# Cutting VectorE's side operations beside the indirect gathers into pieces of 256 to 400 elements

## The edit

The product of an edge-weight chunk becomes four of 256 elements; the comparison and the reduce of the counts become three each (384, 256 and 256 elements); each one-hot of 512 elements becomes two of 256; the comparison and the product of the chunk places become four each of 400 elements. The semaphore increment sits on the last piece. The reduce of the edge weights (1024 elements) and that of the chunk places (1600) stay whole.

```diff
--- before.py
+++ after.py
@@ -55,6 +55,11 @@
 EW_P, EW_C = 125, 16
 EW_N = E // EW_P
 EW_CHUNKS = EW_N // EW_C
+
+
+EW_PIECE = 4
+CNT_PIECES = ((0, 3), (3, 5), (5, 7))
+KC_PIECE = 8
 
 PB = 8
 PLACES = ET // PB
@@ -1129,7 +1134,10 @@
 
             def ew_chunk(c, q, turn):
                 dve.wait_ge(s_ewl[q], 32 * (turn + 1))
-                link(V.tensor_tensor(za[:, q, 0, :, :], za[:, q, 0, :, :], za[:, q, 1, :, :], ALU.mult))
+                for d in range(0, EW_C, EW_PIECE):
+                    to = za[:, q, 0, d:d + EW_PIECE, :]
+                    ins = V.tensor_tensor(to, to, za[:, q, 1, d:d + EW_PIECE, :], ALU.mult)
+                link(ins)
                 link(V.tensor_reduce(ew_r[:], za[:, q, 0, :, :], AX.X, ALU.add))
                 V.tensor_copy(ew_t[:, bass.ds(c * EW_C, EW_C)], ew_r[:]).then_inc(s_ewc, 1)
 
@@ -1142,8 +1150,13 @@
                     ew_chunk(i * 2 + u // 16, u // 16, i)
                 if u % 16 == 13:
                     h = i * 2 + u // 16
-                    link(V.tensor_scalar(hs_eq, hs_row, srow[0:TB, bass.ds(h, 1)], None, ALU.is_equal))
-                    V.tensor_reduce(cnt[:, bass.ds(h, 1), :].rearrange("p h b -> p (h b)"), hs_eq, AX.X, ALU.add)
+                    for b0, b1 in CNT_PIECES:
+                        ins = V.tensor_scalar(hs_eq[:, b0:b1, :], hs_row[:, b0:b1, :], srow[0:TB, bass.ds(h, 1)],
+                                              None, ALU.is_equal)
+                    link(ins)
+                    for b0, b1 in CNT_PIECES:
+                        V.tensor_reduce(cnt[:, bass.ds(h, 1), b0:b1].rearrange("p h b -> p (h b)"),
+                                        hs_eq[:, b0:b1, :], AX.X, ALU.add)
 
             lead_in(PASS_L0, rel, w_l)
             gather_pass(PASS_L0, 0, SORT_AT, X, D, rel, w_l, b_i)
@@ -1281,17 +1294,25 @@
 
             def places(j, q):
 
-                at = bass.ds(j * B4, B4)
-                row = irow[:].rearrange("p (k c) -> p k c", k=1).broadcast_to((P, B4, P))
+                row = irow[:].rearrange("p (k c) -> p k c", k=1).broadcast_to((P, 2, P))
                 for t, to, done in ((hi_f, hi_m, s_hi), (lo_f, lo_m, s_lo)):
-                    V.tensor_tensor(to[:, q], row, lanes(t[:, at], P, P), ALU.is_equal).then_inc(done, 1)
+                    for k in range(0, B4, 2):
+                        ins = V.tensor_tensor(to[:, q, k:k + 2], row, lanes(t[:, bass.ds(j * B4 + k, 2)], P, P),
+                                              ALU.is_equal)
+                    ins.then_inc(done, 1)
 
             def chunk_places(v):
 
                 def over(t):
-                    return t[:, bass.ds(v, 1), :].broadcast_to((P, KC, HB))
-                link(V.tensor_tensor(above, lanes(ccol[:], P, HB), over(starts), ALU.is_ge))
-                link(V.tensor_tensor(above, above, over(jump), ALU.mult))
+                    return t[:, bass.ds(v, 1), :].broadcast_to((P, KC_PIECE, HB))
+
+                def pieces(op):
+                    for k in range(0, KC, KC_PIECE):
+                        ins = op(slice(k, k + KC_PIECE))
+                    return ins
+                link(pieces(lambda at: V.tensor_tensor(above[:, at], lanes(ccol[:, at], P, HB), over(starts),
+                                                       ALU.is_ge)))
+                link(pieces(lambda at: V.tensor_tensor(above[:, at], above[:, at], over(jump), ALU.mult)))
                 link(V.tensor_reduce(cix_f[:], above, AX.X, ALU.add))
                 V.tensor_tensor(cix[:, bass.ds(v * KC, KC)], cix_f[:], ccol[:], ALU.add).then_inc(s_cix, 1)
```

## The computation

```python
edge_index = jnp.stack([src, dst])
h = relu(_layernorm(x)); x = x + _L0_gnn_ref(h, src, dst, edge_weight, eps)
h = relu(_layernorm(x)); x = x + _L1_gnn_ref(h, edge_index, edge_attr_64, edge_attr_64_n2, ...)
h = relu(_layernorm(x)); x = x + _L2_gnn_ref(h, edge_index, edge_type_16, ...)
h = relu(_layernorm(x)); x = x + _L3_gnn_ref(h, edge_index, W, b)
# L0: (1 + eps) * h + segment_sum(h[src] * edge_weight[:, None], dst)
# L1: ew = sum(z * edge_attr, axis=1); three times:
#     agg = segment_sum(ew[:, None] * (h @ conv_weight[i])[src], dst); h = gru(agg, h)
# L2: relu(sum over edges of alphas[rel] * (h @ w_rel)[src], added at dst, plus (h @ update) by edge)
# L3: (h + mean over edges of h[col], added at row = src) @ W.T + b
```

## Baseline

| | busy us | share of the span |
|---|---|---|
| GpSimd (POOL) | 4888.5 | 72% |
| VectorE (DVE) | 3720.1 | 55% |
| TensorE matmul (PE) | 3364.2 | 50% |
| TensorE weight load | 2730.6 | 40% |
| ScalarE (ACT) | 888.0 | 13% |

### Its profile

How to read it: one execution, slowest core, us unless ns; L and a number is a source line. 1 busy time by engine, 2 the same in 40 slices (tenths; PEclk the granted TensorE clock), 3 DMA queues, 4 the chain that set the end, 5 groups by cost and what they waited for, 6 DMA issues and landing times.

```text
span 6787.3 us, 87193 instructions
## 1 busy us (share of the span) xinstructions
PE 3364.2 (50%) x13602; PEld 2730.6 (40%) x13603; DVE 3720.1 (55%) x12646; ACT 888.0 (13%) x2184; POOL 4888.5 (72%) x5075
## 2 busy tenths in 40 slices
PE   3343334444446555555655554596444444444444
PEld 2333333433334444444455444333333333333334
DVE  5666665666666555556566664444454445333334
ACT  1000002000001211111311110043333333000000
POOL 5777776777774577777777777665777775777775
PEclk5555556555556766666766665597555555555555
DMA  4333332223232121111112112154211111111112
GB/s 128 102 101 104 100 103 79 72 73 74 73 74 54 52 52 51 52 52 51 44 51 52 51 51 53 39 186 160 52 52 52 52 52 53 52 53 52 53 52 58
DMA packets 261979, 469.49 MB, mean 69 GB/s; under 512 B 91761, under 2 KB 166994, under 8 KB 255459
## 3 DMA queue, kind: packets, MB, share of 16 engines
q0 software_dynamic: 158800, 311.43, 18.3%
q1 hardware_dynamic: 68353, 81.08, 3.5%
q10 hardware_dynamic: 34578, 74.24, 3.5%
HBM read 389.97 MB, written 78.45 MB: 69 GB/s over the span
## 4 chain that ended last, share of the span: by engine, by line
POOL 43%; DMA 23%; issue 16%; PE 13%; DVE 3%; ACT 1%; DVEq 0%; ACTq 0%; POOLq 0%; SPq 0%
POOL G L574 42%; DMA G<-h_rows,ix_src 20%; PE ps L672 13%; DMA G<-t_rows,pos 1%; PE ps L731 1%; DMA t_rows<-G 0%; DVEq L1109 0%; DMA h_rows<-HNA 0%; DVE HNA L1120 0%; DVE gate L1485 0%; DVE M L1100 0%; DVE bst L1050 0%; DMA h_rows<-HS 0%; ACT G L1724 0%; ACTq L1551 0%
## 5 line engine op out<-in xcount | busy, mean ns | idle before, releaser
L574 POOL DMA_INDIRECT G<-h_rows,ix_src x3928 | 3821.4, 973 | 1332.7 <-issue 1032.5
L672 PE MATMUL ps<-G,M 128*128 x10000 | 2571.2, 423 | 3240.3 <-SPq L493 2405.0
L672 PEld LDWEIGHTS ps<-G,M 128*128 128x128 f32 x10000 | 2183.7, 312 | 3588.3 <-issue 3581.4
L1120 DVE TENSOR_TENSOR HNA<-HNA,ps 128x128 f32 (+1 forms) x3328 | 955.0, 287 | 1471.8 <-PE ps L672 1458.2
L1100 DVE TENSOR_SCALAR M<-irow,rel,w_l 128x128 f32<-128x128 f32 x3328 | 1201.7, 365 | 212.7 <-issue 206.9
L574 POOL DMA_INDIRECT G<-t_rows,pos x784 | 752.4, 960 | 263.2 <-issue 225.9
L1120 DVE TENSOR_TENSOR HTA<-HTA,ps 128x129 f32 x840 | 243.1, 289 | 548.8 <-PE ps L672 547.6
L672 PE MATMUL ps<-sorting 128*128 128x128 f32 x1568 | 448.5, 384 | 0.7 <-ACT sorting L1648 0.7
L1648 ACT ACTIVATE sorting<-sorting,pk 128x128 f32<-128x128 f32 x784 | 250.5, 390 | 1477.3 <-DVE sorting L1287 1474.6
L1120 DVE TENSOR_TENSOR X<-X,ps 128x128 f32 x832 | 239.0, 287 | 306.7 <-PE ps L672 305.4
L1724 ACT ACTIVATE G<-G,pk 128x128 f32<-128x128 f32 x784 | 315.0, 402 | 691.8 <-DMA G<-t_rows,pos 691.7
(11 more groups left out here) (258 smaller groups left out, 2205.0 us busy)
## 6 DMA issues: line engine op xcount, KB each, us to landing
G<-h_rows,ix_src POOLq DMA_INDIRECT x3928, 2.5
t_rows<-G SPq DMA_DIRECT2D x49, 1024.0 KB, 3.9
HTA<-in_edge_attr_n ACTq DMA_DIRECT2D x50, 500.0 KB
HTA<-in_edge_attr ACTq DMA_DIRECT2D x50, 500.0 KB
sorting<-q_flat ACTq DMA_DIRECT2D x98, 196.0 KB, 3.3
G<-t_rows,pos POOLq DMA_INDIRECT x784, 2.5
h_rows<-HS SPq DMA_DIRECT2D x33, 256.0 KB
h_rows<-HNA SPq DMA_DIRECT2D x26, 256.0 KB
```

Of the source, the lines that this page charges most:

```text
L574: return nc.gpsimd.indirect_dma_start(to, None, table, bass.IndirectOffsetOnAxis(ap=ix, axis=0))
L672: return nc.tensor.matmul(dst, lhsT, rhs, start=start, stop=stop, skip_group_check=True)
L1120: V.tensor_tensor(to, to, ps[:, u % SLOTS, 0:n], ALU.add).then_inc(s_add, 1)
```

## Forecast, written ahead of the run

GpSimd's gathers were taken to bound the kernel. Of about 85 us they lose, 25 us would return in the first pass and 20 in the others, 45 in all: 6736 us, 8 times in 10 between 6708 and 6763.

## Timing with the edit

New time over old: 0.9912, so faster.

The changed kernel takes 6723.65 us (median of seven runs, 6718.68 to 6725.77), the kernel before in the same series 6782.71 us: 59 us less, a ratio of 0.9912 with a 95% interval of 0.9901 to 0.9923. The profiled execution took 6714.85 us against 6789.32 us. These two stand 74.5 us apart, farther than the medians.

The account below looks back on a forecast made before the run.

Parts of the forecast that it names:

- Gathers bound the kernel where the change acts: Wherever the change acts, GpSimd issues gathers back to back, 161 per undisturbed 200 us; VectorE and TensorE idle a third and more.
- A gather waits for the end of the one operation under way: Beside a 1.22 us product, a gather takes 1.82 us instead of 0.95, seemingly needing something VectorE holds until that operation ends.
- The loss grows with the length, to nearly nothing at 0.56 us; the place pass loses nothing: Gather loss: large at 1.22 us, about 0.08 us per 0.69 us one-hot, nearly nothing at 0.56; place pass keeps 161.
- The loss in all, put at 85 us: Gathers lose 40 to 45 us in the first pass and some 40 us in the two sorting passes, about 85 together.
- the first term: First pass: 8 of 161 gathers lost, 5%, some 40 to 45 us over 784 gathers.
- the second: Two sorting passes, one whole, one three quarters full: 5 of 161 gathers lost, 3%, some 40 us, chunk places included.
- A little over half of it comes back, 45 us: If a gather can pass each piece, 25 us return in the first pass, 20 us in the others, 45 in all.
- its two sums: The gains expected: 25 us in the first pass and 20 us in the others.
- The reduces stay whole and may keep their part: The uncut VectorE reduces may go on costing the gathers their part of the loss; no size given.
- Added pieces cost VectorE 0.06 us each, which it has in slack: Some 1,100 added pieces cost about 0.06 us each in fixed time, falling on VectorE, which has the slack.
- The way to the other side: VectorE overlaps pieces, letting nothing in between; gathers lose 10 to 20 us more, about 6797 us; chance of slower 0.04.

## Review

### Why the prediction was right

The cause of the 59 us: GpSimd's gathers are the path of these passes, and one that starts while VectorE runs an operation of certain kinds, one that reads two tensors in SBUF above all, waits until that one operation ends. Pieces of 256 to 400 elements leave the number of gathers that are hit nearly as it was and shorten the wait of each. The gathers' time beyond an undisturbed 0.945 us each fell from 123 to 58 us over the profiled execution. With the product of 1024 elements replaced by a reduce of the same length that reads one tensor (so that the edge weights leave out one factor), and nothing cut, the kernel took 6755.2 us against 6780.4, and the excess of the first pass fell from 44 to 15 us: it is the hold, not the length of VectorE's work.

What the gathers no longer lose gives the time of every variant. (Lost time here is that of gathers more than 13 ns above the median gather of the same trace, since that median is 947 ns in four of the traces and 944 ns in the other four.)

| kernel | gathers lose, us | less than before | time gained, us (interval) |
|---|---|---|---|
| before | 108.9 | | |
| the change | 44.0 | 64.9 | 59 (52 to 67) |
| only the product cut | 90.5 | 18.4 | 13.5 (6 to 19) |
| the product a reduce of one input | 81.3 | 27.6 | 25 (16 to 35) |
| only the one-hots cut | 83.7 | 25.2 | 26 (17 to 36) |
| a wait behind the counts' reduce | 99.6 | 9.3 | 8 (3 to 16) |
| the counts in float32 | 109.7 | -0.8 | 0 (one run) |
| the change, pieces of half the size | 39.8 | 69.1 | 67 (54 to 77) |

- *Gathers bound the kernel where the change acts.* Right. The first pass became 31.5 us shorter and its 784 gathers 31.6 us; the sorting passes 13.5 and 14.5 us, their gathers 13.1 and 14.7 us.
- *A gather waits for the end of the one operation under way.* Right, and the traces are sharper: most late gathers end 0.819 us after the end of a VectorE operation, within about 4 ns, which puts their asking 0.126 us after their start. By the rule that the Trainium skill states (page "SBUF — State Buffer", section "Who interferes with whom": two SBUF inputs contend with a GpSimd instruction that reads SBUF, and a reduce never contends) the product and the one-hots hold and the reduces don't; the traces agree, with 50 of 50 products hitting a gather before and a gather of 0.95 us inside the float32 reduce. Not all that holds reads two tensors, though: 28 comparisons and 156 builds of a tile's one-hot, which read one, held a gather to their end as well.
- *The loss grows with the length, to nearly nothing at 0.56 us; the place pass loses nothing.* Right for the operations that hold, but kind was taken for length. The place pass lost 7.7 us by all its gathers (the window that was read was its best). Of its four operations of 0.56 us two read two tensors in SBUF and cost 5.2 us; an addition from PSUM and a reduce, as long, held no gather.
- *The loss in all, put at 85 us: 40 to 45 in the first pass, 40 in the two that sort.* It was 44.4 and 56.8 us, 101 in all. Both terms are smaller than their own rows give: 200 us held 153 gathers in place of 161, which is 51 us over 784 gathers, and 156 in place of 161 is 31 us over 784, or 55 over one and three quarters passes. So the first term was good partly by luck, and the second was a slip of working. Both sorting passes lost 28.4 us, the one with three quarters of the one-hots as much as the full one.
- *A little over half of it comes back, 45 us.* This is the term that was mis-sized, by its base and by its share. The first pass gave 31.6 us where 25 were said, the sorting passes 27.8 us where 20 were: 59.4 of 101 us, or 59% and not 53. With the one-hots cut alone the kernel was 26 us faster, with the product cut alone 13.5 us (6 to 19), which leaves some 20 us of the 59 for the counts and chunk places; the trace puts 17 us there. The prediction had them inside its two sums, without a size of their own.
- *The reduces stay whole and may keep their part.* Wrong: the float32 reduces that the change left whole have no part. Gathers that start inside them take 0.94 to 0.95 us. Only the reduce of the counts lost time, 7.5 us, and it was cut. The hold there came with the build of the next tile's one-hot, queued behind it: with one wait put between the two, and nothing cut, the kernel took 7.7 us less (6775.5 against 6783.3), and no gather was held there.
- *Added pieces cost VectorE 0.06 us each, which it has in slack.* Right in kind: 784 pieces, not 1,100, made it 56 us busier, 0.07 us each, and nothing of it shows in the time. With pieces of half the size again it is 111 us busier still, and the kernel took 6713 us, not more.
- *The way to the other side: overlapped pieces let nothing in between, 6797 us.* It did not happen at this size. The pieces do overlap, four products of 0.42 us each take 1.43 us in all, but every held gather got through at the end of the piece it met: of the 40 that were held by a product piece none waited longer than 0.25 us, and the mean is 0.15 us. With pieces of 128 elements it did happen to ten gathers: they waited through three to five pieces and lost 8.5 us together.

Left open: the counts and the chunk places were not cut alone, so their 17 to 20 us are what the trace and the difference say. What exactly is held is inferred from the distances in time. Why some gathers wait through several pieces of 128 elements, and why a one-hot's build queued behind a reduce holds them before it runs, is not explained. The cut one-hots still cost 17.5 us at 132 hits.

### What to carry to other kernels

Where GpSimd's indirect transfers are the path, look at the duration of each one and line up the late ones with the operations of VectorE; a fixed distance between two ends names the holder. Then either shorten the single operation that holds, which cuts the wait of each hit and not the number of hits (and count, for very short pieces, the gathers that wait through several), or choose an operation that doesn't hold; VectorE's extra fixed cost is free only while it has slack. And look at what stands in the queue behind a long harmless operation: an operation that holds, queued there without a wait, can hold from before the long one ends.

### What the runs showed of the hardware that was not expected

- A build of a tile's one-hot (a comparison times a scalar, 0.34 us, one tensor input) that is queued behind a reduce of 1.09 us holds up gathers during the last 0.6 us of the reduce: 1.54 us for one that starts 0.44 us into it. One that starts 0.27 us into it is on time. Held gathers get through 0.07 us after the reduce ends. With a wait between the two they take 0.95 us.
- A one-hot of 512 elements, which reads two tensors in SBUF, holds from some 0.15 us after its recorded start to its end (149 gathers). An addition with one input in SBUF and one in PSUM, 0.56 us long, holds nothing (27 gathers asked in it after its first 0.16 us).
- Overlapping pieces can hold as one: ten gathers waited through three to five one-hot pieces of 128 elements, 0.20 us from end to end, and took up to 1.92 us; among pieces of 256 elements none did.
- The median gather is 947 ns in four of the traces and 944 ns in the other four. In the mean the undisturbed ones lie 2.5 ns apart, which over 4,712 gathers makes 12 us between two traces of like kernels.
- A comparison of 896 elements with one tensor input holds as well (28 of 50 hit a gather, 6.3 us), written in bfloat16 or in float32 (27 of 50, 7.7 us). It runs at 0.77 ns per element, where the product of two tensors needs 1.19.
- An operation longer than the 1.25 us from gather to gather hits one every time: the fourteen operations of 1600 elements hit fourteen and cost 0.75 us each. The float32 reduce of 1600 elements right behind them holds none:

```profile
2628.23 1.83 DVE L1294 TENSOR_TENSOR gate<-gate,jump 128x1600 f32<-128x1600 f32 x1
2629.31 1.56 POOL L574 DMA_INDIRECT G<-h_rows,ix_src  x1 [0.30 <-issue]
2630.09 1.82 DVE L1295 TENSOR_REDUCE cix_f<-gate 128x32 f32<-128x1600 f32 x1
2631.18 0.95 POOL L574 DMA_INDIRECT G<-h_rows,ix_src  x1 [0.30 <-issue]
```

The gather at 2629.31 waits for the product's end at 2630.06; the one at 2631.18 starts 1.09 us into the reduce and is not late.
